# A relation message sweep: one 48-column look-up per tile, and a VectorE selection that also sums three bf16 parts

## The edit

One matmul per tile takes 48 columns of the window (the 16 of each part, without the spare ones) and writes them side by side in PSUM; before, three matmuls of 17 columns accumulated in the same 17. VectorE's product with the relation selection now covers 48 columns per edge in place of 16, against a selection repeated three times (`kind_hot`, copied once ahead of the loop), and its sum for each edge and head runs over 13 terms (12 products and the negative score) in place of 5.

```diff
-        terms = mem.two("terms", [P, G, H3, R + 1])
+        terms = mem.two("terms", [P, G, H3, PARTS * R + 1])
+        kind_hot = mem.sb("kind_hot", [P, T, PARTS * R])
...
-        look = [ps_q[k][:, 0:G * LC].rearrange("p (g c) -> p g c", g=G) for k in range(2)]
+        look = [ps_q[k][:, 0:G * PARTS * RH].rearrange("p (g c) -> p g c", g=G) for k in range(2)]
...
-                act.activation(terms[k][:, :, :, R], r.e[:, bass.ds(m * G, G), :], ACT.Copy, scale=-1.0).then_inc(score_in, 1)
+                act.activation(terms[k][:, :, :, PARTS * R], r.e[:, bass.ds(m * G, G), :], ACT.Copy, scale=-1.0).then_inc(score_in, 1)
...
                 for j in range(G):
-                    for n in range(PARTS):
-                        last = pe.matmul(look[k][:, j, :], hot_t[k][:, j * P:(j + 1) * P], win[k][:, j // 2, n * LC:(n + 1) * LC],
-                                         start=n == 0, stop=n == PARTS - 1)
+                    rows_of_node = win[k][:, j // 2, :].rearrange("v (n c) -> v n c", c=LC)[:, :, 0:RH]
+                    last = pe.matmul(look[k][:, j, :].rearrange("p (n c) -> p n c", c=RH), hot_t[k][:, j * P:(j + 1) * P], rows_of_node,
+                                     start=True, stop=True)
...
+            for n in range(PARTS):
+                dve.tensor_copy(kind_hot[:, :, n * R:(n + 1) * R], r.type_hot[:, :, :]).then_inc(kinds_set, 1)
             dve.wait_ge(cleared, 3)
             dve.wait_ge(moved, R + 1)
+            dve.wait_ge(kinds_set, PARTS)
...
-                dve.tensor_tensor(terms[k][:, :, :, 0:R], look[k][:, :, 0:RH].rearrange("p g (r h) -> p g h r", r=R),
-                                  r.type_hot[:, bass.ds(m * G, G), :].unsqueeze(2).to_broadcast([P, G, H3, R]), ALU.mult).then_inc(mul_done, 1)
+                dve.tensor_tensor(terms[k][:, :, :, 0:PARTS * R], look[k][:, :, :].rearrange("p g (n h) -> p g h n", h=H3),
+                                  kind_hot[:, bass.ds(m * G, G), :].unsqueeze(2).to_broadcast([P, G, H3, PARTS * R]), ALU.mult).then_inc(mul_done, 1)
```

More of the change, by code:

```diff
@@ L1616, in relation_edges @@
                       "msg_done", "seg_done", "z_added", "sum_added", "moved", "cleared"))
+        kinds_set = mem.sem("kinds_set")
         block = mem.block()
```

## The program it belongs to

```python
for r in range(R):
    mask = (edge_type == r)[:, None]
    h = (x @ W[r]).reshape(N, H, D)
    e_src = jnp.einsum('ehd,hd->eh', h[src], attn_src[r])
    e_dst = jnp.einsum('ehd,hd->eh', h[dst], attn_dst[r])
    e = jax.nn.leaky_relu(e_src + e_dst, negative_slope=NEG_SLOPE)
    e_for_max = jnp.where(mask, e, -1e+30)
    e_max = jnp.maximum(jax.ops.segment_max(e_for_max, dst, num_segments=N), 0.0)
    e_exp = jnp.where(mask, jnp.exp(e - e_max[dst]), 0.0)
    e_sum = jax.ops.segment_sum(e_exp, dst, num_segments=N)
    alpha = e_exp / (e_sum[dst] + 1e-08)
    msg = alpha[:, :, None] * h[src]
    out_rel = jax.ops.segment_sum(msg, dst, num_segments=N)
    out = out + out_rel.reshape(N, H * D)
```

## Baseline

| | |
|---|---|
| time, median of 3 runs | 2868.71 us (2867.09 to 2872.12) |
| time of the profiled execution | 2873.14 us |
| its span in the profile | 2871.4 us |
| TensorE matmuls, busy | 1868.0 us (65%) |
| TensorE weight loads, busy | 1302.1 us (45%) |
| VectorE, busy | 1794.9 us (63%) |
| ScalarE, busy | 915.3 us (32%) |
| GpSimd, busy | 1434.4 us (50%) |
| first product of selection and look-up to the last (line 1717) | 2499.3 to 2773.0 us |

### Profiler output for the unedited kernel

The page is one execution under the profiler, slowest core; times in us unless marked ns, Lnnn a source line. Parts: engine busy times, 40 slices in busy tenths (PEclk is TensorE's granted clock), DMA queues, the critical chain, the costliest instruction groups (busy, mean ns, idle before and its releaser), DMA issues. The chain is left out here.

```text
span 2871.4 us, 48388 instructions
## 1 busy us (share of the span) xinstructions
PE 1868.0 (65%) x12113; PEld 1302.1 (45%) x12113; DVE 1794.9 (63%) x4264; ACT 915.3 (32%) x1705; POOL 1434.4 (50%) x1413
## 2 busy tenths in 40 slices
PE   1599988993425666666549999634444444399973
PEld 1478767872323343434325555322222222289971
DVE  5677777773665767676565341326666666467767
ACT  1365556540222333333026768310000000011101
POOL 2477777750027777777220000037777777344442
PEclk9655666555765656566569999765555555555555
DMA  3443434434012222222436657064444444133320
GB/s 106 134 116 113 117 112 118 113 89 137 0 30 57 57 57 57 57 57 57 136 129 190 189 165 228 23 126 118 117 118 117 117 117 118 58 114 110 116 69 23
DMA packets 194019, 293.02 MB, mean 102 GB/s; under 512 B 83383, under 2 KB 132914, under 8 KB 193702
## 3 DMA queue, kind: packets, MB, share of 16 engines
q1 hardware_dynamic: 124742, 161.59, 18.6%
q0 software_dynamic: 46592, 109.98, 14.7%
q10 hardware_dynamic: 22624, 20.71, 2.2%
HBM read 224.20 MB, written 67.93 MB: 102 GB/s over the span
## 5 line engine op out<-in xcount | busy, mean ns | idle before, releaser
L519 POOL DMA_INDIRECT rows<-row_table,idx x416 | 397.9, 956 | 145.3 <-issue 132.1
L519 POOL DMA_INDIRECT rows<-h_table,idx x416 | 399.5, 960 | 136.3 <-issue 125.0
L519 POOL DMA_INDIRECT kv<-kv_table,idx x416 | 393.5, 946 | 146.6 <-issue 141.7
L633 PE MATMUL ps_a<-key_hot,low_hot 128*128 128x396 bf16 (+1 forms) x832 | 327.3, 574 | 171.7 <-DVE grid L642 171.7
L1261 PE MATMUL ps<-t,counts 128*128 128x384 bf16 x1875 | 310.8, 330 | 24.8 <-DVE t L1274 18.7
L633 PEld LDWEIGHTS ps_a<-key_hot,low_hot 128*128 128x128 bf16 x832 | 107.9, 141 | 337.1 <-DVE grid L642 191.4
L1238 ACT ACTIVATE counts<-raw,scale 128x2560 bf16<-128x2560 uint8 (+1 forms) x105 | 228.6, 2197 | 94.4 <-PE ps L1261 89.9
L619 ACT ACTIVATE apart<-iota_lo,lows 128x128 f32<-128x128 f32 x832 | 254.4, 388 | 3.4
L1261 PEld LDWEIGHTS ps<-t,counts 128*128 128x128 bf16 x1875 | 184.8, 99 | 151.3 <-issue 25.8
L609 DVE TENSOR_SCALAR key_hot<-iota,keys 128x396 bf16<-128x396 int16 (+1 forms) x832 | 240.6, 360 | 13.1 <-DVE keys L604 0.2
L1477 PE MATMUL ps_m<-tagged_t,spread 76*128 76x512 bf16 x312 | 151.7, 625 | 103.5 <-ACT tagged_t L1442 66.1
(11 more groups left out here) (311 smaller groups left out, 3134.2 us busy)
## 6 DMA issues: line engine op xcount, KB each, us to landing
raw<-a_bytes SPq DMA_DIRECT2D x90, 640.0 KB, 3.9
spill<-rows SPq DMA_DIRECT2D x52, 528.0 KB
rows<-spill SPq DMA_DIRECT2D x52, 528.0 KB, 3.7
a_bytes<-grid ACTq DMA_DIRECT2D x6, 1792.0 KB, 14.8
a_bytes<-grid ACTq DMA_DIRECT2D x6, 1408.0 KB, 12.7
kv<-kv_table,idx POOLq DMA_INDIRECT x416
rows<-row_table,idx POOLq DMA_INDIRECT x416
rows<-h_table,idx POOLq DMA_INDIRECT x416
```

Of the source, the lines that this page charges most:

```text
L519: pool.indirect_dma_start(rows[:, j, :], None, table, bass.IndirectOffsetOnAxis(idx[:, j:j + 1], 0)).then_inc(rows_in, 16)
L633: last = pe.matmul(a.ps[u][:, 0:a.width], a.low_hot[k][:, (u * QE + j) * P:(u * QE + j + 1) * P], a.key_hot[k][u][:, j, :], start=j == 0, ...
```

## On the chip

The edit cost 0.57% of the run time.

| | before | changed |
|---|---|---|
| time, median | 2869.12 us (2867.09 to 2872.12) | 2884.08 us (2883.72 to 2890.22) |
| span of the profiled execution | 2871.4 us | 2882.2 us |
| first product of the sweep to the last | 273.7 us | 285.4 us |
| pace of the sweep, two steps | 10.72 us | 11.24 us |
| first instruction of the stage (`rung`) to the first product | 23.9 us | 26.6 us |

The changed kernel is slower by 15.0 us by the medians: ratio 1.0057, 95% interval 1.0041 to 1.0073 (ratios are taken over all runs and can differ a little from the quotient of the medians). The two profiled executions lie only 10.8 us apart, since in that of the changed kernel the stage began 3.1 us earlier (at 2472.3 against 2475.4 us), behind work that the change doesn't touch; so the stage is compared by itself.

What follows compares the result with a forecast made beforehand. VectorE was taken to set the pace, nearly tied with TensorE: 1.08 us more per two steps less 0.16 us slack, 0.46 us a step, 24 us in 52, gave 2893 us, between 2880 and 2903 us.

Steps and rivals of the forecast that it cites:

- VectorE's own order of work: In the sweep's steps, VectorE's operations plus its own address loading set the pace, but for about 0.16 us in two steps.
- 256 more elements cost 0.27 us in each operation: VectorE's product (128 to 384 elements) and sum (160 to 416) each grow 0.27 us, at 1.06 ns an element.
- 0.54 us a step, less the slack of 0.16 us in two: VectorE's longer product and sum add 1.08 us per two steps, less 0.16 us slack: 0.46 us a step, 24 us in 52.
- The idle 0.95 us is VectorE's own loading of addresses, so VectorE sets the pace: VectorE's shorter idle ahead of its first addition, 0.95 us, is address loading in each step, not waiting for wide sums.
- TensorE then waits for the messages: TensorE's look-up loses 16 of 24 matmuls, an estimated 0.4 us a step, which TensorE then spends waiting for messages.
- The strongest case against: Both VectorE idles are waits for TensorE, whose saving counts: about 0.3 us a step faster, 2853 us; chance of faster 0.06.
- The copies lie under GpSimd's clearing and cost about nothing: Copies of the type selection ahead of the sweep run beside GpSimd's clearing and cost about nothing.

## Looking back

### Why the prediction was right, and where it was wrong

**The outcome.** The forecast was 2893 us, slower by 0.8%, between 2880 and 2903 us; measured were 2884.08 against 2869.12 us, slower by 15.0 us (ratio 1.0057, 1.0041 to 1.0073). The direction was right: the change takes from TensorE work whose time comes back as waiting, and gives VectorE work that lies in the path that sets the pace. That path was read wrongly: the forecast took VectorE's own order of work for it, where it is a loop through four engines. Product and sum lie in both, so the sign came out either way, but the loop pays for them half as often. The size was too large: 24 us were forecast for the sweep, which took 11.7 us more. The copies ahead of it, put at nothing, cost 2.7 us and made up for a part of that.

**The main cause.** The sweep's pace is a loop through the work of four engines that closes every two steps: the wide sums end, VectorE adds them up and does the next product and sum, ScalarE the exponential, GpSimd the messages, TensorE the wide sums. It took 10.72 us before and 11.24 us after. VectorE's longer product and sum alone, with 24 look-up matmuls a step as before, gave 11.24 us and a ratio of 1.0052; the look-up alone gave 10.72 us. 26 pairs of steps at 0.52 us make 13.5 us; between the first product and the last it was 11.7 us, since in the profile of the kernel before one early pair took 12.09 us, for a wait on a transfer, against 10.91 us in the changed kernel.

**"256 more elements cost 0.27 us in each operation": right.** The product grew by 0.268 us, the sum by 0.266 us. The Trainium skill ("Vector Engine (DVE) Microarchitecture Reference", section 5.2, measured stream behaviour) states 1.0417 ns a column for built-in operations of one or two sources; the traces agree, with 1.047 and 1.039 ns an element.

**"0.54 us a step, less the slack of 0.16 us in two": wrong, and this is the term that was mis-sized.** The forecast took VectorE's own order of work for the pace, so that each step pays for each of its operations. In the loop that does close, a pass takes two steps and holds one product and one sum. Each 0.27 us is paid once in two steps: the longer product alone made 10.97 us of 10.72, the longer sum alone 10.98 us. The forecast was 0.46 us a step; 0.26 us was paid.

**"The idle 0.95 us is VectorE's own loading of addresses, so VectorE sets the pace": the first half agrees with the traces, the second is not borne out.** Of VectorE's two idle times in the kernel before, the shorter one, 0.95 us, was its own: where the wide sums had ended 2.2 us earlier it still took 0.95 us. But it stood in the step beside the loop. The longer one, 1.12 us, ended 0.31 us after the wide sums did and closed the loop; in every run that loads addresses the first addition of that step came 0.3 us after the wide sums, after anything from 0.56 to 1.13 us of idle time. The loading was no fixed price either: the shorter idle time fell to 0.81 us in the changed kernel, and to 0.68 us when product and sum were moved ahead of the turned one-hot. That move changes no work of VectorE, yet it took the pace from 11.24 to 10.92 us; with VectorE's sum of work as the pace it would have changed nothing. The margin is small, though: in the changed kernel the two idle times are 0.84 and 0.81 us. Additions at fixed addresses, which load nothing, made the kernel faster than before (2867.11 against 2873.49 us), as VectorE's own order would have it; but the additions themselves took 1.22 us in place of 1.86 us, and the loop with them comes to 10.40 us, at a pace of 10.37 us. With addresses from the step's number and no loading the pace was 10.82 us, because the loop then ran through the other of the two steps, which doesn't hold the 0.4 us of idle time at the branch of the program's loop. No run took the loading away and left the rest of the loop as it was.

**"TensorE then waits for the messages": right.** The look-up fell by 0.31 us a step (0.4 us was estimated), and TensorE's weight loads waited 38.2 us for messages in place of 13.4 us. The strongest case against, that TensorE's saving would count and give 2853 us, fell: with the look-up changed alone the pace was that of before, 10.72 us, and the time 0.13% above.

**"The copies lie under GpSimd's clearing and cost about nothing": wrong by 2.7 us.** They start beside it, but one copy took 14.5 us, and the first product came 26.6 us after the start of the stage in place of 23.9 us. 11.7 and 2.7 us, both from the profiles, make 14.4 us, against 15.0 us by the medians.

### What to carry to other kernels

In a staggered loop, find the chain that closes on itself before charging an operation once a step: follow each wait to what released it until the same wait comes again, and divide by the steps that lie between. An engine with idle time in each step can still stand in that loop; its operations then cost their length once in each pass, whichever engine looks busy. Work that is taken away beside the loop, as the look-up here, comes back as a wait, even on an engine whose other work lies in the loop.

### What the hardware showed unexpectedly

In the changed kernel, one of three equal copies of 128x1664 float32 on VectorE took 14,516 ns and the others about 1,010 ns; the long one ran while GpSimd cleared its accumulators, and the chain of copies ended (2489.1 us) after that clearing did (2486.4 us):

```profile
2472.74 16.38 DVE L1703 COPY kind_hot<-type_hot 128x1664 f32<-128x1664 f32 x3
...
2475.19 11.18 POOL L1639 MEMSET acc<- 128x13312 f32 x1
```

The first copy's end, at about 2487.3 us (2472.74 plus 14.5), is 0.9 us after the clearing's, close to the 1.0 us of an undisturbed copy. The Trainium skill ("SBUF — State Buffer", section "Who interferes with whom") says that VectorE's copies can enter a mode that uses a port pair shared with GpSimd, and that whoever issues first then blocks the other fully; these rows agree with the copy held by the clearing. No run here moved the copies elsewhere.
